# Tile 0 projects k before q and v, POOL's memsets stand around DVE's rounding, and PE runs unread products while it waits

## The chip, the core and the metric

The kernel runs on one core of one Trainium2 chip. A core has a matmul engine (PE, whose weight loads the profile lists as PEld), a vector engine (DVE), an activation engine (ACT), a general engine (POOL), and a queue engine (SP) that here only issues DMAs. Each runs its own list of instructions in order and waits on semaphores for the others. The metric is the device time in microseconds of one execution; the median of three runs is given, beside one profiled execution.

## The reference, cut to what matters

Four layers over 4096 tokens (2 rows of 2048) of 128 features, each followed by a residual add and a normalisation:

```python
x = norm(x + linear_attention(x, Wq, Wk, Wv, Wo, bo))   # 16 heads of 8, chunks of 128 tokens
x = norm(x + int8_linear(x, weight_int8, weight_scale, bias))   # scale from the maximum of all x
x = norm(x + gated_recurrence(x, W, b, ln_w, ln_b))
x = norm(x + mixture_of_experts(x, Wg, W1, W2, W3, Ws1, Ws2, Ws3))

# the attention, for each chunk (phi = elu + 1, mask = lower triangle, state carried on):
A = phi_q @ phi_k.T * mask
num, den = A @ v + phi_q @ S, sum(A) + phi_q . z + EPS
out = num / den;  S = S + phi_k.T @ v;  z = z + sum(phi_k)
```

The change lies wholly in the attention layer, in what is computed for the first 512 tokens.

## The kernel before

The tokens are cut into 8 tiles of 512, and a tile into 4 chunks of 128. The attention runs first over all tiles (`attn_tile`, 32 chunks); a ramp follows, because the int8 layer needs the maximum over everything that the attention gave; the other layers then run tile by tile. Nothing is ordered by a scheduler: each engine's list is written out by hand in its own block, and semaphores join them.

Ahead of the first chunk stands a prologue for tile 0. The steps, with the names of the code:

- PE transposes the four square weights (`weights_turned(0)`, reads `w_nat`) and x (`x_transposed(0, 0)`); ACT copies them out of PSUM as `wT`, `xT` and, rounded to fp32r, `xT_hi`.
- DVE rounds: `wT_hi`, `wT_lo` (`split_turned(0)`, L1079 and L1081), then `xT_lo` (L1254). The last is what the semaphore `xTlo_ready` tells.
- PE projects: `project_v` (four fp32 products, eight records in the trace), `project_q` and `project_k`, each three products of 512 columns (`product3`: hi·hi, lo·hi, hi·lo, the lines L1652, L1653, L1656). q lies in `ps_proj`, bank 5, which the transposes also use; k of tile 0 has bank 4 and v bank 6.
- DVE copies the mask (`causal_spans`, four short copies into `causal_half`). phi is computed by ACT (exp) and DVE (a minimum, then a combined maximum and add): `exp_q`, `qT`; `exp_k`, `kT`.
- `k_heads` is kT masked once for each of four head groups. DVE makes two of the four (`first_heads`), POOL the other two (`split_heads(0, 0)`); the semaphore `kheads_p` reaches 4 when all are there.
- PE transposes kT (`k_transposed`, which needs the bank that q lay in) and ACT copies it as `k_tok` and `k_first` (`front_ktok`). ACT copies v as `v_tok` (`front_v`) and spreads it into `v_own`, 16 small copies in tile 0 (`own_values(0, 0, b)`, four for each b).
- PE spreads three rows over the partitions (`rows_spread`, the product `bank<-rows,ones_row`), computes the scores of chunk 0 (`score(0, ..)`, 32 products), then `key_values(0, ..)`, and transposes x of tile 1 (`x_transposed(1, 1)`). Chunk 0 of `attn_tile(0, 0)` follows: `from_state`, `attend` for two halves, `from_first_half`, then `project_v(1)`, `score(1)`, `key_values(1)`, `project_q(1)`.
- POOL begins with constants (`consts_ready` ends them), then memsets: `v_tok` (both buffers, to one: semaphore `v_ones`), the mask `causal`, `state`, `kv_own`, `k_first`, `v_own` (to zero, with four strips of ones), for buffer 0 and for buffer 1 (`attention_zeros(p)`, semaphores `kfirst_zero` and `vown_set`). After `split_heads(0, 0)` comes `x_low(1)`, which makes `xT_lo` of tile 1 for `project_q(1)`, and then `keep_residual(0, 0)` and the first eighth of the expert weights (`split_weights(0)`), which come by DMA.

The two buffers of a tensor (`v_own[0]`, `v_own[1]`) read alike in the trace.

## Time and profile before

| | us |
|---|---|
| median of 3 runs | 539.54 |
| lowest, highest | 538.26, 539.56 |
| the profiled execution, whole | 539.21 |
| its span of instructions | 537.4 |
| PE busy in the span | 489.7 (91%) |
| DVE busy | 402.4 (75%) |
| ACT busy | 325.3 (61%) |
| POOL busy | 303.0 (56%) |

The rows of a timeline give the start and the duration of a run of like instructions. Products overlap in PE, and their ends are modelled, so the price of a product is read from one start to the next, not from its duration.

### The profile page before, as it was taken

The numbers are of one execution on the slowest core, as the hardware profiler recorded it, in microseconds if no ns is written. First come the engines' busy times: TensorE is split into PE (matmuls) and PEld (weight loads), VectorE is DVE, ScalarE is ACT, GpSimd is POOL, SyncE is SP. The second block draws the span as 40 slices with busy tenths as digits, with TensorE's granted clock in tenths as the row PEclk, the third lists the DMA queues.
The fourth block names the chain that finished last, engine by engine and source line by source line (L and its number), as shares of the span: only waits on it lengthen the run. The fifth ranks groups of instructions, "written<-read, shape, count | busy, mean of one in ns | idle before, by whom it ended". The sixth has DMA issues, their size and how long they took to land. (4 is left out here: it accounts for less than half of the span.)

```text
span 537.4 us, 12660 instructions
## 1 busy us (share of the span) xinstructions
PE 489.7 (91%) x4283; PEld 393.2 (73%) x4283; DVE 402.4 (75%) x1110; ACT 325.3 (61%) x718; POOL 303.0 (56%) x411
## 2 busy tenths in 40 slices
PE   5899999999999687889999999999999999999994
PEld 3788888888887565667777777777677777777783
DVE  4386596696686867776787887887887886888685
ACT  3654765755753326458657657757657757656653
POOL 8443463463563214176576576676676676657563
PEclk9999999999999889999999999999999999999998
DMA  5610000000000000000000000000000000000001
GB/s 140 151 43 1 22 23 3 23 22 3 2 3 3 1 1 2 1 1 0 2 0 2 20 1 1 21 1 2 20 2 1 21 0 2 21 1 1 21 0 40
DMA packets 15077, 8.36 MB, mean 16 GB/s; under 512 B 1603, under 2 KB 15014, under 8 KB 15014
## 3 DMA queue, kind: packets, MB, share of 16 engines
q1 hardware_dynamic: 15014, 7.56, 5.2%
q8 instruction: 34, 0.56, 0.4%
q14 instruction: 29, 0.24, 0.2%
HBM read 5.46 MB, written 2.10 MB: 14 GB/s over the span
## 5 line engine op out<-in xcount | busy, mean ns | idle before, releaser
L1026 POOL TENSOR_TENSOR hid_lo<-hid,hid_hi 128x512 fp32r<-128x512 f32 (+1 forms) x111 | 143.6, 1295 | 96.9 <-ACT hid_hi L732 93.4
L1530 DVE TENSOR_TENSOR gu<-bank0to,w_bc 128x512 f32<-128x512 f32 x88 | 60.6, 689 | 31.6 <-PE bank0to L1656 29.8
L1652 PE MATMUL bank0to<-x3T_hi,w_hi 128*128 128x512 f32 (+1 forms) x192 | 78.5, 409 | 0.0
L1656 PE MATMUL bank0to<-x3T_lo,w_hi 128*128 128x512 f32 (+1 forms) x192 | 75.9, 395 | 0.1
L1653 PE MATMUL bank0to<-x3T_hi,w_lo 128*128 128x512 f32 (+1 forms) x192 | 75.7, 394 | 0.0
L732 ACT ACTIVATE hid_hi<-hid 128x512 fp32r<-128x512 f32 (+1 forms) x112 | 69.9, 624 | 7.3 <-DVE hid L1538 6.0
L1135 DVE TENSOR_TENSOR scores<-bank0to,causal_half 128x768 f32<-128x768 f32 x32 | 30.6, 956 | 45.4 <-PE bank0to L1723 45.3
L1534 DVE TENSOR_TENSOR hid<-gu,bank0to 128x512 f32<-128x512 f32 x64 | 44.0, 687 | 20.0 <-ACT bank0to L721 18.3
L721 ACT ACTIVATE bank0to<-bank0to 128x512 f32<-128x512 f32 x64 | 37.6, 587 | 29.5 <-PE bank0to L1656 29.4
L1652 PE MATMUL bank<-hid_hi,w_hi 128*128 128x512 f32 (+1 forms) x112 | 44.8, 400 | 0.0
L1656 PE MATMUL bank<-hid_lo,w_hi 128*128 128x512 f32 (+1 forms) x112 | 44.4, 397 | 0.1
L1653 PE MATMUL bank<-hid_hi,w_lo 128*128 128x512 f32 (+1 forms) x112 | 44.3, 395 | 0.0
L1656 PEld LDWEIGHTS bank0to<-x3T_lo,w_hi 128*128 128x128 f32 (+1 forms) x192 | 35.8, 186 | 9.3 <-DVE x3T_lo L1460 0.5
L529 ACT ACTIVATE v_own<-v_tok 32x128 f32<-32x128 f32 x128 | 40.5, 316 | 3.0
L1652 PEld LDWEIGHTS bank0to<-x3T_hi,w_hi 128*128 128x128 f32 (+1 forms) x192 | 35.9, 187 | 7.4 <-ACT x3T_hi L700 0.2
L1653 PEld LDWEIGHTS bank0to<-x3T_hi,w_lo 128*128 128x128 f32 (+1 forms) x192 | 36.0, 187 | 7.3
L1723 PE MATMUL bank0to<-qT,k_heads 32*128 32x64 f32 (+1 forms) x1024 | 36.2, 277 | 0.0
L1723 PEld LDWEIGHTS bank0to<-qT,k_heads 32*128 32x128 f32 x1024 | 32.6, 190 | 4.4 <-issue 1.3
L985 POOL TENSOR_TENSOR rstd<-var_eps,minus_half 128x4 f32<-128x4 f32 x27 | 29.5, 1094 | 4.0
L1765 PE MATMUL bank<-scores,v_own 128*36 128x64 f32 (+1 forms) x1024 | 30.0, 213 | 0.0
L1765 PEld LDWEIGHTS bank<-scores,v_own 128*36 128x36 f32 x1024 | 26.5, 117 | 4.7 <-issue 0.3
L888 POOL TENSOR_SCALAR k_heads<-kT,in_quad 128x512 f32<-128x512 f32 x30 | 20.6, 702 | 12.8 <-DVE kT L1114 12.8
(257 smaller groups left out, 1167.5 us busy)
## 6 DMA issues: line engine op xcount, KB each, us to landing
x_cur<-in_L_attn_x_dram SPq DMA_DIRECT2D x8, 256.0 KB, 2.8
out_dram<-x SPq DMA_DIRECT2D x7, 256.0 KB, 2.3
w_ff<-in_L_ffn_W_dram SPq DMA_DIRECT2D x2, 704.0 KB, 5.8
w_ff<-in_L_ffn_W_dram SPq DMA_DIRECT2D x8, 88.0 KB, 3.8
w_ff<-in_L_ffn_Ws_dram SPq DMA_DIRECT2D x2, 176.0 KB, 6.6
w_nat<-in_L_attn_W_dram SPq DMA_DIRECT2D x1, 256.0 KB, 3.4
out_dram<-x SPq DMA_DIRECT2D x2, 128.0 KB, 1.8
w_raw<-in_L_ffn_weight_int_dram SPq DMA_DIRECT2D x1, 128.0 KB, 3.6
```

Of the source, the lines that this page charges most:

```text
L529: nc.scalar.activation(v_own[p][32 * r:32 * r + 32, :, QUADS * b:QUADS * (b + 1), r, 0:D], v_tok[p][32 * b:32 * b + 32, :, r::4, 0:D], ACT ...
L721: nc.scalar.activation(ps_g[j % 3][:], ps_g[j % 3][:], ACT.Silu).then_inc(s["silu_ready"], 1)
L732: nc.scalar.activation(hid_hi[b][0:m], hid[b][0:m], ACT.Copy).then_inc(s["hi_ready"], 1)
L1026: nc.gpsimd.tensor_tensor(hid_lo[b][0:m], hid[b][0:m], hid_hi[b][0:m].bitcast(F32), ALU.subtract)\
L1135: nc.vector.tensor_tensor(scores[:], ps_scores, causal_half[:].unsqueeze(1).to_broadcast([P, QUADS, SCORES]), ALU.mult).then_inc(s["masked ...
L1530: nc.vector.tensor_tensor(gu[j % 2][:], ps_u[j % 2][:], w_bc[p][:], ALU.mult)\
L1534: nc.vector.tensor_tensor(hid[b][:], gu[j % 2][:], ps_g[j % 3][:], ALU.mult)\
L1652: nc.tensor.matmul(o, w1, x_hi, start=first, stop=False)
L1653: nc.tensor.matmul(o, w0, x_hi, start=False, stop=False)
L1656: return nc.tensor.matmul(o, w1, x_lo, start=False, stop=last)
L1723: ins = nc.tensor.matmul(ps_scores[:, g, at:at + span], k_heads[p][rows, 4 * n + b, :, :].rearrange("p r j -> p (r j)"), qT[p][rows, end - ...
L1765: ins = nc.tensor.matmul(ps_numT[rows, end - size:end], v_own[p][:, n, QUADS * b + g, :, :].rearrange("p r d -> p (r d)"), scores[:, g, at ...
```

## The change

On PE, DVE and ACT tile 0 takes k first, then q, then v. On PE `project_k(0)` waits for the two hi operands before its first product and for `xTlo_ready` only before its third. The scores of chunk 0 stand ahead of `rows_spread`. A function `keep_warm(n)` is new: n products of the identity with itself into a part of bank 3 which nothing reads before the scores overwrite it. It stands at three waits: 5 after the constants, 2 after the transposes of x, 9 ahead of `k_transposed`.

On POOL the mask, `v_tok[0]` and the 2304 wide memset of `v_own[0]` come first. POOL then waits for `xTlo_ready`, and after that come the strips of `v_own[0]`, `k_first[0]`, `v_tok[1]`, `state`, `carry`, `keep` and `kv_own`. The zeros of buffer 1 stand behind `split_heads(0, 0)`. POOL also takes eight of ACT's sixteen copies into `v_own[0]` (the semaphore `vown_pool` counts them); DVE makes its second `k_heads` after qT. The semaphore `one_set` is merged into `z_set`.

```diff
@@ ACT @@
-                    act.wait_ge(s["vown_ready"], 16 * (t - 1))
+                    act.wait_ge(s["vown_ready"], 16 * (t - 1) - 8)
+                    if t == 2:
+                        act.wait_ge(s["vown_pool"], 8)
...
             front_x(0)
+            front_k(0)
+            front_q(0)
             front_v(0, 0)
-            front_q(0)
-            front_k(0)
             for b in range(2):
                 own_values(0, 0, b)
             front_ktok(0, 0)
-            for b in range(2, 4):
-                own_values(0, 0, b)
             rows_out()
@@ POOL @@
-            for p in range(2):
-                nc.gpsimd.memset(v_tok[p][:], 1.0).then_inc(s["v_ones"], 1)
-
             for r in range(4):
                 part = causal[32 * r:32 * r + 32, :]
...
+            nc.gpsimd.memset(v_tok[0][:], 1.0).then_inc(s["v_ones"], 1)
+            nc.gpsimd.memset(v_own[0][:], 0.0).then_inc(s["vown_set"], 1)
+            pool.wait_ge(s["vown_set"], 1)
...
+            pool.wait_ge(s["xTlo_ready"], 1)
+            for r in range(4):
+                nc.gpsimd.memset(v_own[0][32 * r:32 * r + 32, :, :, r, D:DV], 1.0).then_inc(s["vown_set"], 1)
+                pool.wait_ge(s["vown_set"], 2 + r)
+            nc.gpsimd.memset(k_first[0][:], 0.0).then_inc(s["kfirst_zero"], 1)
+            nc.gpsimd.memset(v_tok[1][:], 1.0).then_inc(s["v_ones"], 1)
             nc.gpsimd.memset(state[:], 0.0).then_inc(s["state_zero"], 1)
...
-            attention_zeros(0)
-            attention_zeros(1)
...
             split_heads(0, 0)
+            pool.wait_ge(s["v_ready"], 1)
+            pool.wait_ge(s["vown_set"], 5)
+            pool.wait_ge(s["kheads_p"], 4)
+            for b in (2, 3):
+                for r in range(4):
+                    if b > 2 or r:
+                        pool.wait_ge(s["vown_pool"], 4 * b + r - 8)
+                    nc.gpsimd.tensor_copy(v_own[0][32 * r:32 * r + 32, :, QUADS * b:QUADS * (b + 1), r, 0:D],
+                                          v_tok[0][32 * b:32 * b + 32, :, r::4, 0:D]).then_inc(s["vown_pool"], 1)
+            pool.wait_ge(s["vown_pool"], 8)
+            attention_zeros(1)
             x_low(1)
@@ DVE @@
-            def first_heads():
+            def first_heads(part):
...
+            front_k(0, 0)
+            first_heads(0)
             front_q(0, 0)
-            front_k(0, 0)
-            first_heads()
+            first_heads(1)
@@ PE @@
                 pe.wait_ge(s["xTlo_ready"], t + 1)
-                pe.wait_ge(s["wT_split"], 1)
...
-                product3(bank_k(t)[:], wT_hi[:, 1, :], wT_lo[:, 1, :], xT_hi[:], xT_lo[:], True, True).then_inc(s["k_ps"], 1)
+                else:
+                    pe.wait_ge(s["xThi_ready"], 1)
+                    pe.wait_ge(s["wT_split"], 1)
+                product3(bank_k(t)[:], wT_hi[:, 1, :], wT_lo[:, 1, :], xT_hi[:], xT_lo[:], True, True,
+                         None if t else ("xTlo_ready", 1)).then_inc(s["k_ps"], 1)
...
+            def keep_warm(n):
+
+                for _ in range(n):
+                    nc.tensor.matmul(pb[3][:, 0:P], ident[:], ident[:], start=True, stop=True)
+
             pe.wait_ge(s["consts_ready"], 1)
+            keep_warm(5)
             weights_turned(0)
             x_transposed(0, 0)
+            keep_warm(2)
             pe.wait_ge(s["w_tr_copied"], 1)
+            project_k(0)
+            project_q(0)
             project_v(0)
-            project_q(0)
-            project_k(0)
+            keep_warm(9)
             k_transposed(0, 0)
+            score(0, 0, 0, 0)
             rows_spread()
             pe.wait_ge(s["state_zero"], 5)
-            score(0, 0, 0, 0)
```

How PE's list reads from the copies of x to the first key_values, before (`bank<-wT,xT` is v, the lines L1652 to L1656 are q and then k, `bank<-ident,kT` the transposes of k):

```order
L1648 MATMUL bank<-ident,x_cur 128x128 x3
L1688 MATMUL bank<-wT,xT 128x128 [waits xT_ready,w_tr_copied]
L1688 MATMUL bank<-wT,xT 128x128 x3
L1652 MATMUL bank<-xT_hi,wT_hi 128x512 [waits wT_split,xTlo_ready,xThi_ready]
...
L1656 MATMUL bank<-xT_lo,wT_hi 128x512
L1648 MATMUL bank<-ident,kT 128x128 [waits k_ready,q_ready]
L1648 MATMUL bank<-ident,kT 128x128 x3
L1668 MATMUL bank<-rows,ones_row 128x384 [waits wl_rows]
L1723 MATMUL bank0to<-qT,k_heads 128x64 [waits q_ready,masked,kheads_p,state_zero]
```

and after:

```order
L1846 MATMUL bank0to<-ident 128x128 x2
L1668 MATMUL bank<-xT_hi,wT_hi 128x512 [waits wT_split,xThi_ready,w_tr_copied]
L1669 MATMUL bank<-xT_hi,wT_lo 128x512
L1672 MATMUL bank<-xT_lo,wT_hi 128x512 [waits xTlo_ready]
...
L1704 MATMUL bank<-wT,xT 128x128 x3
L1846 MATMUL bank0to<-ident 128x128 x9
L1664 MATMUL bank<-ident,kT 128x128 [waits k_ready,q_ready]
L1664 MATMUL bank<-ident,kT 128x128 x3
L1742 MATMUL bank0to<-qT,k_heads 128x64 [waits masked,q_ready,kheads_p]
```

The projection that feeds the longest tail of other engines' work now comes first, v last, and nine unread products fill the place where PE waited for kT; `rows_spread` has moved behind the scores.

POOL's list from the mask on, after:

```order
L846 MEMSET v_tok 128x576 [waits span_set]
L847 MEMSET v_own 128x2304
L867 MEMSET v_own 32x64 [waits xTlo_ready,vown_set]
L867 MEMSET v_own 32x64 [waits vown_set] x3
L869 MEMSET k_first 128x512 [waits vown_set]
L870 MEMSET v_tok 128x576
L871 MEMSET state 128x768
L872 MEMSET carry 128x1
L873 MEMSET keep 128x4
L874 MEMSET kv_own 128x512
L876 MEMSET keep 128x1 [waits state_zero]
```

and before:

```order
L842 MEMSET v_tok 128x576
L846 AFFINE_SELECT causal<-causal 32x64
L846 AFFINE_SELECT causal<-causal 32x64 [waits span_set] x3
L864 MEMSET state 128x768 [waits span_set]
...
L867 MEMSET kv_own 128x512
L869 MEMSET keep 128x1 [waits state_zero]
L857 MEMSET k_first 128x512
L858 MEMSET v_own 128x2304
L861 MEMSET v_own 32x64 [waits vown_set] x4
L857 MEMSET k_first 128x512 [waits vown_set]
```

The wide memset of `v_own` stood behind `state`, `kv_own` and `k_first`, and now stands ahead of them; what follows it waits for DVE's `xT_lo`. From `k_first` to `kv_own` six memsets stand with no wait between them.

## Rows read from the trace of the kernel before

**Rows 1.** The page, busy time, share of the span and instructions, PE

```profile
PE 489.7 (91%) x4283; PEld 393.2 (73%) x4283; DVE 402.4 (75%) x1110; ACT 325.3 (61%) x718; POOL 303.0 (56%) x411
```

**Rows 2.** Timeline of PE: start, duration, engine, line, operation, tiles, form, count, [idle before]

```profile
5.27 1.09 PE L1648 MATMUL bank0to<-ident,w_nat 128*128 128x128 f32 x4 [5.27 <-DMA w_nat<-in_L_attn_Wo_dram]
...
7.99 2.05 PE L1688 MATMUL bank<-wT,xT 128*128 128x128 f32 x8 [0.78 <-ACT xT L485]
10.71 0.77 PE L1652 MATMUL bank<-xT_hi,wT_hi 128*128 128x512 f32 x1 [0.67 <-DVE xT_lo L1254]
11.27 0.63 PE L1653 MATMUL bank<-xT_hi,wT_lo 128*128 128x512 f32 x1
11.70 0.63 PE L1656 MATMUL bank<-xT_lo,wT_hi 128*128 128x512 f32 x1
...
15.57 1.09 PE L1648 MATMUL bank<-ident,kT 128*128 128x128 f32 x4 [1.97 <-DVE kT L1114]
16.59 1.64 PE L1668 MATMUL bank<-rows,ones_row 1*128 1x384 f32 x2
17.45 2.33 PE L1723 MATMUL bank0to<-qT,k_heads 32*128 32x64 f32 x32
...
24.86 1.11 PE L1688 MATMUL bank<-wT,xT 128*128 128x128 f32 x8
25.89 1.09 PE L1723 MATMUL bank0to<-qT,k_heads 32*128 32x64 f32 x32
...
27.42 0.49 PE L1652 MATMUL bank<-xT_hi,wT_hi 128*128 128x512 f32 x1
```

**Rows 3.** Timeline of DVE, the prologue, and the same cast late in the attention

```profile
7.03 2.25 DVE L1079 CAST wT_hi<-wT 128x512 fp32r<-128x512 f32 x1 [4.22 <-ACT wT L468]
...
9.92 0.68 DVE L1254 TENSOR_TENSOR xT_lo<-xT,xT_hi 128x512 fp32r<-128x512 f32 x1
10.52 2.54 DVE L1128 COPY causal_half<-causal 128x64 f32<-128x64 f32 x4
13.10 0.48 DVE L1099 TENSOR_SCALAR exp_q<-exp_q 128x512 f32<-128x512 f32 x1
13.61 0.69 DVE L1104 SCALAR_TENSOR_TENSOR qT<-bank,exp_q 128x512 f32<-128x512 f32 x1
...
180.82 0.42 DVE L1079 CAST wT_hi<-wT 128x512 fp32r<-128x512 f32 x1
```

**Rows 4.** Timeline of POOL, same columns

```profile
3.95 1.14 POOL L846 TENSOR_SCALAR_AFFINE_SELECT causal<-causal 32x64 f32<-32x64 f32 x4
...
6.98 2.02 POOL L858 MEMSET v_own<- 128x2304 f32 x1
9.05 1.16 POOL L861 MEMSET v_own<- 32x64 f32 x4
10.27 0.53 POOL L857 MEMSET k_first<- 128x512 f32 x1
10.73 2.03 POOL L858 MEMSET v_own<- 128x2304 f32 x1
...
15.71 1.64 POOL L888 TENSOR_SCALAR k_heads<-kT,in_quad 128x512 f32<-128x512 f32 x2 [1.72 <-DVE kT L1114]
23.19 1.26 POOL L853 TENSOR_TENSOR xT_lo<-xT,xT_hi 128x512 fp32r<-128x512 f32 x1 [5.84 <-ACT xT_hi L487]
...
26.59 0.61 POOL L914 CAST w_hi<-w_ff 128x176 fp32r<-128x176 f32 x2
```

**Rows 5.** Timeline of ACT, same columns

```profile
7.74 0.59 ACT L487 ACTIVATE xT_hi<-bank 128x512 fp32r<-128x512 f32 x1
...
14.14 2.70 ACT L529 ACTIVATE v_own<-v_tok 32x128 f32<-32x128 f32 x8
...
17.36 0.58 ACT L517 ACTIVATE k_first<-bank 64x512 f32<-64x512 f32 x1
```

**Rows 6.** Busy times by stretch: us, PE, PEld, DVE, ACT, POOL, granted clock, DMA

```profile
185.30:191.90 6.60, 5.35 (x15) 3.53 (x15) 4.57 (x19) 1.76 (x3) 0.84 (x2) 0.50 0.00 0
```

More of the change, by code:

```diff
@@ L312, in build_program @@
             "wl_square wl_gates wl_int8 wl_rows wl_cols wl_router wl_ff x_loaded out_stored z_set consts_ready "
-            "one_set v_ones state_zero ff_pad_zero w_tr w_tr_copied w8_cast w8T_ready rows_bc_ps rows_bc_ready "
+            "vown_pool v_ones state_zero ff_pad_zero w_tr w_tr_copied w8_cast w8T_ready rows_bc_ps rows_bc_ready "
             "gate_bh_ready quad_ready router_hi router_ready ff_hi ff_split out_rstd out_shift "
@@ L825, in _ @@
             nc.gpsimd.affine_select(out=ident[:], in_=ident[:], compare_op=ALU.not_equal, fill=1.0, base=0,
-                                    pattern=[[-1, P]], channel_multiplier=1).then_inc(s["one_set"], 1)
+                                    pattern=[[-1, P]], channel_multiplier=1).then_inc(s["z_set"], 1)
             nc.gpsimd.affine_select(out=head_of_2[:], in_=head_of[:], compare_op=ALU.is_ge, fill=0.0, base=0,
-                                    pattern=[[-4 * D, QUADS], [-D, 4]], channel_multiplier=1).then_inc(s["one_set"], 1)
-            pool.wait_ge(s["one_set"], 2)
+                                    pattern=[[-4 * D, QUADS], [-D, 4]], channel_multiplier=1).then_inc(s["z_set"], 1)
+            pool.wait_ge(s["z_set"], 5)
             nc.gpsimd.affine_select(out=head_of[:], in_=head_of_2[:], compare_op=ALU.is_ge, fill=0.0, base=D - 1,
-                                    pattern=[[4 * D, QUADS], [D, 4]], channel_multiplier=-1).then_inc(s["one_set"], 1)
-            nc.gpsimd.memset(ones_row[:], 1.0).then_inc(s["one_set"], 1)
-            pool.wait_ge(s["one_set"], 4)
-            nc.gpsimd.memset(minus_magic[:], -MAGIC).then_inc(s["one_set"], 1)
-            pool.wait_ge(s["one_set"], 5)
+                                    pattern=[[4 * D, QUADS], [D, 4]], channel_multiplier=-1).then_inc(s["z_set"], 1)
+            nc.gpsimd.memset(ones_row[:], 1.0).then_inc(s["z_set"], 1)
+            pool.wait_ge(s["z_set"], 7)
+            nc.gpsimd.memset(minus_magic[:], -MAGIC).then_inc(s["z_set"], 1)
+            pool.wait_ge(s["z_set"], 8)
             nc.gpsimd.memset(minus_half[:], -0.5).then_inc(s["consts_ready"], 1)
@@ L1115, in front_k @@
                   .then_inc(s["k_ready"], 1)
-            def first_heads():
+            def first_heads(part):
                 dve.wait_ge(s["k_ready"], 1)
-                for r in range(2):
+                for r in (part,):
                     nc.vector.tensor_scalar(k_heads[0][:, :, r, :], kT[0][:].rearrange("p (q j) -> p q j", j=32),
@@ L1757, in attend @@
             def attend(c, n, p, t, h):
-                if n == 0:
-                    pe.wait_ge(s["vown_ready"], 16 * t + 8 * (h + 1))
+                if n == 0 and t == 0:
+                    pe.wait_ge(s[("vown_ready", "vown_pool")[h]], 8)
+                elif n == 0:
+                    pe.wait_ge(s["vown_ready"], 16 * t + 8 * h)
                 pe.wait_ge(s["masked"], c + 1)
```

## The prediction

> **What bounds the kernel now.** I read the page first, then the timelines of the engines over the first 30 us, where all that changes lies. PE is busy for 91% of the span [rows 1], so what PE gains at its start is worth its full length unless something else comes late. The timeline of PE has two things to see. First, its waits: 0.78 us for xT, 0.67 us for DVE's xT_lo, and 1.97 us for kT, which ends at 15.57 [rows 2]. From there to 24.86, where the projection of v for tile 1 begins, PE never stops. Second, its speed: the 32 score products take 2.33 us at 17.45 and 1.09 us at 25.89, the eight v records 2.05 us at 7.99 and 1.11 us at 24.86 [rows 2]. A step of 512 columns is 0.43 us (11.27 to 11.70), which is 1.2 GHz, and the later speed is 2.4 GHz. So the prologue and all of chunk 0 run at the lower level of the clock, after an engine that had stood still again and again, and the upper one comes near 24.8.
>
> DVE has the reason for the waits. Its cast for wT_hi takes 2.25 us at 7.03 and 0.42 us at 180.82 [rows 3]; POOL's memset of v_own runs from 6.98 to 9.00 [rows 4], and the cast ends 0.28 us behind it. The four copies of the mask, issued at 10.52, are done at 13.06 [rows 3]; POOL's second such memset ends at 12.76 [rows 4]. DVE's phi of q, at 13.10, is therefore late by the memsets.
>
> **The change, part by part.** All times are on the clock of the profiled execution (539.21 us, of which 1.81 lie outside the span of 537.4; it stands 0.33 below the median of 539.54).
>
> *The rounding.* POOL's mask ended at 5.09 with both v_tok memsets ahead of it [rows 4]; mask and one v_tok will end no later, and the wide memset adds 2.02: 7.1 at the most, and 6.6 once the other v_tok (0.5 us) is out of the way. The cast finds POOL idle and takes 0.42: it ends at 7.45, and wT_lo with its wait takes the 0.64 that lie between the cast's end (9.28) and 9.92, hence 8.1. xT_lo then needs xT_hi, which ACT ends at 8.33 [rows 5], so it runs from 8.36 to 9.05, where it ended at 10.60: 1.55 us earlier.
>
> *k first.* PE starts k at 8.5. The first two products take 0.56 and 0.43 (10.71, 11.27, 11.70 in [rows 2]), the third finds xT_lo done, and k is there at 10.1. The exponential is 0.6 of ACT, as its copies are, so DVE could start the minimum at 10.8. A minimum and its combination take 0.51 + 0.69 [rows 3]: kT at 12.05, a k_heads of about 0.5, then q's pair to 13.8, then the last k_heads. POOL's two, 1.64 [rows 4], begin at 12.9 behind its memsets (the v_own strips 1.16, k_first 0.53, v_tok and kv_own as wide, state 0.7: 9.15 to 12.7). All four are there near 14.8, against 17.35 before.
>
> *v last.* At the lower speed q ends near 11.4 and v near 12.9. ACT copies it (0.6), spreads eight pieces (2.70) and then copies k twice, 1.10 from 16.84 to 17.94 before [rows 5]. That gives 17.4, and key_values waits for it. The eight spreads taken off ACT lay behind k_tok and cost nothing there; before and after, PE was busy over them.
>
> *The unread products.* Each of the identity products is two records like those of v, 0.21 us apiece at the lower speed (24.86 and 7.99 have eight such, 2.05 us). Five begin with the constants, before 2.7, and take 2.1 + 0.2: they end ahead of 5.27, when the weights arrive [rows 2]. Two, 0.85 us, end near 8.0, ahead of k at 8.5. Both are free. Nine follow v: 3.8 us at 1.2 GHz, 1.9 at 2.4. They end at 16.7 or, if the upper level comes near 13, at 15. Ahead of them kT and q are ready at 13.8, so they may hold PE up by 1 to 3 us; but key_values waits for ACT until 17.4 anyway, and four transposes (0.5) and the scores (1.09) fit in between. What they are worth is the clock. From 15.57 to 24.86 PE had 9.3 us of unbroken work at the lower level; from the end of the scores, 19.78, to 24.86 it had 5.1 us, which by the two ratios above (0.47 and 0.54) becomes 2.5. So 17.5 + 2.5 = 20.0 to 20.3 for v of tile 1, against 24.86; 2.56 later, at 22.6 to 22.9, comes q of tile 1, against 27.42 [rows 2].
>
> *POOL's new load.* The queue that could not be moved for free is this one. POOL takes eight copies of 32 partitions by 128 elements; no row has that operation. The nearest are the strips of 32x64 at 0.29 each, a cast of 128x176 at 0.31 [rows 4], and ACT's own at 0.34 [rows 5]. I take 0.36 with its wait (nearest to the cast), and 0.29 to 0.6 as ends, the upper one being twice the cast for a strided read. They run from 14.8 to 17.7; attend's second half needs them near 19.4, so they are hidden, with 1.7 us to spare. Behind them now stand the zeros of buffer 1, 0.53 + 2.03 + 1.16 = 3.7 [rows 4], so x_low(1) starts at 21.5 and ends, 1.26 later, at 22.8, where it ended at 24.45 with PE needing it at 27.42. It had 3 us of slack and now has none: q of tile 1 starts at 22.9. That is what ends last, and it gives 27.42 - 22.9 = 4.5 us. With 0.6 for a copy it is 24.8 and 2.6 us.
>
> From there on every tile is the same as before. Sum: 539.21 - 4.4 = 534.8; against the median 535.1. I say 535.0.
>
> **Where a rule and a row differ.** The six memsets from k_first to kv_own stand with no wait between them, from 10.3 to 12.7, and the minimum for k is issued at 10.8 among them. Before, the mask copies were issued at 10.52, k_first ended at 10.80, and the next memset still ran in 2.03 us, as it does alone (2.02), with the copies done only behind it [rows 3, 4]: DVE wasn't let in at that boundary. The Trainium skill, "SBUF — State Buffer", section "SBUF: two separate sides", says that POOL and a DVE operation in a two-port mode take the shared port pair by an exclusive lock, for the length of one instruction, whoever starts first. By that rule the minimum waits for one memset, at most 0.7 us, and the sum stays; by the row it may wait for them all, which is the first rival.
>
> **Rivals.**
>
> *The memsets shut DVE out until 12.7.* The minimum for k ends at 13.1, kT at 13.85, q at 15.6, and kheads_p is 4 at 16.2. POOL's copies end at 19.1, its zeros at 22.8, x_low(1) at 24.1: q of tile 1 at 24.2, a gain of 3.2, 536.0. For it: the row above. Against it: it is one boundary, between memsets that were both queued before DVE asked, and no other in the prologue tells.
>
> *The clock rises late.* Before, it rose after 9.3 us without a pause. The same from 8.5 is 17.8: the nine products end at 16.7, transposes and scores end near 18.8, and rows_spread and the rest take 3.1: v of tile 1 at 21.9, q at 24.4, a gain of 3.0, 536.2. For it: that is what the trace shows. Against: ahead of those 9.3 us PE had stood still for 1.97 us, and before that for 0.67 and 0.78; the new stretch follows seven products that leave hardly a gap from 2.7 on.
>
> *Slower: the unread products on the path at the low clock.* If the clock doesn't rise over them, kT's transposes start at 16.7 in place of 15.57, the same 9.3 us of work follow, and tile 1 begins 1.1 us late: 540.6. The point from which it decides: with the rise at R, v of tile 1 starts at 13 + R/2, which passes 24.86 when R is over 23.7. Against it: 15 us of nearly unbroken work by then.
>
> *The gain is given back.* The ramp runs at a granted clock of 0.50 from 185.3 to 191.9, PE busy for 5.35 of the 6.6 us [rows 6], after the thin end of the attention. Another phase of the clock against the work can lengthen or shorten that stretch; half of 5.35 is 2.7 us at the very most, and 1 is likely. Alone it doesn't cancel 4.4, but together with copies of 0.6 it leaves about 1.5: 538.1, no change.
>
> **How the numbers follow.** A measurement of this kernel tells 0.3%, 1.6 us, from no change. The chances: the forecast, within about 1 us of 535.0, 0.47; one of the two partial cases, near 536.1, 0.30; more than forecast (clock up before v, copies at 0.29), near 533.5, 0.08; given back, 0.08; slower, 0.07. The range must leave out no more than 0.2: I take 533.2 to 537.9, which has the ramp's 1 us on either side of the forecast and of the partial cases. Faster: 0.47 + 0.30 + 0.08 = 0.85, plus 0.01 of the case given back: 0.86. Same: 0.07. Slower: 0.07.
>
> **What would show it.** Right: the cast near 0.42 us, xT_lo done near 9.05, scores in about 1.1 us and begun before 16.7, key_values released by ACT's k_first near 17.4, q of tile 1 near 22.9 and released by POOL's xT_lo. The first rival: a minimum for k of over 1.5 us that ends behind kv_own's memset. The second: transposes of kT near 16.7. Wrong altogether: v of tile 1 no earlier than 23, or tile 1 early and the last tile not.

## The result and the profile after

| | before | changed |
|---|---|---|
| median, us | 539.4 (538.26 to 540.62, 20 runs) | 536.87 (535.83 to 539.39, 20 runs) |
| profiled execution, us | 539.21 | 536.67 |
| its span, us | 537.4 | 534.8 |

The ratio is 0.9960 [0.9948, 0.9971]: faster by 0.4%, just over what a measurement can tell. The direction held and the time lies in the range, but the forecast of 535.0 was 1.9 us too low: 2.5 us came of the 4.4 that were summed (2.2 by the means, 539.39 and 537.23).

The page of the changed kernel, against [rows 1], with the granted clock in 40 slices of 13.4 us, and below it the clock row of the kernel before:

```profile
PE 491.7 (92%) x4315; PEld 395.7 (74%) x4315; DVE 399.2 (75%) x1110; ACT 323.0 (60%) x710; POOL 306.2 (57%) x419
...
PEclk9999999999999679999999999999999999999998
```

```profile
PEclk9999999999999889999999999999999999999998
```

Slices 14 and 15 read 6 and 7 where they read 8 and 8 before, and those will matter. The first slices can't be told apart in this row: it reads 9 in both kernels, though PE's products ran at half speed up to 24.8 before [rows 2]. For the front the distance from one product to the next has to tell the clock. The timeline of PE, against [rows 2]:

```profile
8.22 0.60 PE L1668 MATMUL bank<-xT_hi,wT_hi 128*128 128x512 f32 x1 [0.37 <-ACT xT_hi L487]
8.66 0.40 PE L1669 MATMUL bank<-xT_hi,wT_lo 128*128 128x512 f32 x1
8.89 0.50 PE L1672 MATMUL bank<-xT_lo,wT_hi 128*128 128x512 f32 x1
...
10.82 2.17 PE L1846 MATMUL bank0to<-ident 128*128 128x128 f32 x18
13.87 0.66 PE L1664 MATMUL bank<-ident,kT 128*128 128x128 f32 x4 [0.88 <-DVE qT L1119]
14.83 1.09 PE L1742 MATMUL bank0to<-qT,k_heads 32*128 32x64 f32 x32 [0.30 <-POOL k_heads L892]
...
16.56 0.51 PE L1753 MATMUL bank<-v_tok,k_first 128*128 128x144 f32 x2
...
19.37 1.11 PE L1704 MATMUL bank<-wT,xT 128*128 128x128 f32 x8
...
22.94 0.47 PE L1668 MATMUL bank<-xT_hi,wT_hi 128*128 128x512 f32 x1 [0.75 <-POOL xT_lo L854]
...
176.79 1.55 PE L1786 MATMUL bank<-scores,v_own 128*36 128x64 f32 x32
190.34 5.33 PE L1879 MATMUL bank0to<-w_hi,wT_hi 128*128 128x512 f32 x17
195.51 0.60 PE L1664 MATMUL bank<-ident,x 128*128 128x128 f32 x4
...
527.84 0.67 PE L1664 MATMUL bank<-ident,yT 128*128 128x128 f32 x4 [0.52 <-issue]
```

The end of the front is the predicted one: q of tile 1 starts at 22.94 where 22.9 was said, 4.48 us ahead of [rows 2], and what PE waits for is POOL's xT_lo. From 8.22 to 8.66 a product of 512 columns still took 0.44 us, from 8.66 to 8.89 the next took 0.23. DVE, POOL and ACT, against [rows 3 to 5], in a fence each:

```profile
6.81 0.43 DVE L1094 CAST wT_hi<-wT 128x512 fp32r<-128x512 f32 x1 [3.99 <-ACT wT L468]
...
8.15 0.69 DVE L1269 TENSOR_TENSOR xT_lo<-xT,xT_hi 128x512 fp32r<-128x512 f32 x1 [0.19 <-ACT xT_hi L487]
...
10.13 0.72 DVE L1124 TENSOR_SCALAR exp_k<-exp_k 128x512 f32<-128x512 f32 x1 [0.87 <-ACT exp_k L509]
```

```profile
4.66 2.02 POOL L847 MEMSET v_own<- 128x2304 f32 x1
...
10.51 0.86 POOL L870 MEMSET v_tok<- 128x576 f32 x1
...
13.23 1.55 POOL L892 TENSOR_SCALAR k_heads<-kT,in_quad 128x512 f32<-128x512 f32 x2
14.94 2.80 POOL L940 COPY v_own<-v_tok 32x128 f32<-32x128 f32 x8 [0.17 <-POOL k_heads L892]
...
21.52 1.27 POOL L854 TENSOR_TENSOR xT_lo<-xT,xT_hi 128x512 fp32r<-128x512 f32 x1 [0.18 <-POOL v_own L862]
```

```profile
12.10 2.71 ACT L531 ACTIVATE v_own<-v_tok 32x128 f32<-32x128 f32 x8
...
15.33 0.58 ACT L519 ACTIVATE k_first<-bank 64x512 f32<-64x512 f32 x1
```

The cast takes 0.43 instead of 2.25, and POOL's eight copies take 2.80, or 0.35 each. Now the same places of the kernel before, later in its timeline of PE:

```profile
180.57 0.92 PE L1765 MATMUL bank<-scores,v_own 128*36 128x64 f32 x32
...
193.55 4.21 PE L1850 MATMUL bank0to<-w_hi,wT_hi 128*128 128x512 f32 x17
...
198.46 0.66 PE L1648 MATMUL bank<-ident,x 128*128 128x128 f32 x4 [0.71 <-ACT x L608]
...
530.37 0.67 PE L1648 MATMUL bank<-ident,yT 128*128 128x128 f32 x4 [0.52 <-issue]
```

Row against row, the lead of the changed kernel is 4.48 at q of tile 1, 2.95 at x (198.46 against 195.51) and 2.53 at the last product of the kind. Most of the 1.5 us between the first two went at the end of the attention and in the ramp: the last chunk's 32 products of `attend` took 1.55 for 0.92, and the 17 unread products that both kernels have in the ramp 5.33 for 4.21. Busy times of the changed kernel by stretch give the reason (the granted clock is the third value from the end):

```profile
8.50:175.80 167.30, 159.03 (x2742) 139.26 (x2741) 118.33 (x356) 98.12 (x264) 87.55 (x152) 1.00 0.13 32
175.80:179.20 3.40, 3.40 (x43) 2.98 (x41) 3.17 (x12) 0.00 (x0) 0.77 (x1) 0.51 0.00 0
...
182.60:192.80 10.20, 8.95 (x28) 6.45 (x29) 7.55 (x28) 1.69 (x3) 0.59 (x2) 0.50 0.01 2
```

By the steps of the products the upper level, 2.4 GHz, is there from about 8.6 on, in place of 24.8, and by this view it holds until 175.8. From there the clock is at the lower level, 1.2 GHz, for 3.4 + 10.2 us, against 6.9 before (185.2 to 192.1, around [rows 6]). Whether that is the change's doing, or one execution's luck, two traces can't say.

### The profile page after: what moved, and what is told of

Read it like the earlier page. It is cut to its first block and busy times, and to the rows that moved or that the text cites. A ratio compares the mean times of both kernels' runs of the same rounds, so it can differ in the third digit from the quotient of the medians.

```text
span 534.8 us, 12718 instructions
## 1 busy us (share of the span) xinstructions
PE 491.7 (92%) x4315; PEld 395.7 (74%) x4315; DVE 399.2 (75%) x1110; ACT 323.0 (60%) x710; POOL 306.2 (57%) x419
## 5 line engine op out<-in xcount | busy, mean ns | idle before, releaser
L531 ACT ACTIVATE v_own<-v_tok 32x128 f32<-32x128 f32 x120 | 38.0, 317 | 2.8
L1742 PE MATMUL bank0to<-qT,k_heads 32*128 32x64 f32 (+1 forms) x1024 | 35.0, 273 | 0.3 <-POOL k_heads L892 0.3
L1742 PEld LDWEIGHTS bank0to<-qT,k_heads 32*128 32x128 f32 x1024 | 31.5, 186 | 4.6 <-issue 1.0
L900 POOL TENSOR_SCALAR a_var<-a_mv 128x4 f32<-128x4 f32 x7 | 1.4, 197 | 46.4 <-DVE a_mv L1204 46.4
```

The source lines that it names most:

```text
L531: nc.scalar.activation(v_own[p][32 * r:32 * r + 32, :, QUADS * b:QUADS * (b + 1), r, 0:D], v_tok[p][32 * b:32 * b + 32, :, r::4, 0:D], ACT ...
L1742: ins = nc.tensor.matmul(ps_scores[:, g, at:at + span], k_heads[p][rows, 4 * n + b, :, :].rearrange("p r j -> p (r j)"), qT[p][rows, end - ...
```

## The experiments

Every kernel was timed beside the kernel before, whose median lay between 538.87 and 539.74 in the four sets. Rows of different sets are therefore best compared by their ratios: 0.001 is 0.54 us, and the changed kernel itself stands at 0.9957 to 0.9960. None leaves out a part of the computation; unread products only add work whose result nobody reads. My theory was that the front gains what was predicted and that the rest is lost again where the clock falls late; the rivals, that one part of the change gives less than its term, and that the traced execution of before wasn't a typical one.

| kernel | median, us | mean | runs | ratio to before [95%] | q of tile 1 in its trace |
|---|---|---|---|---|---|
| changed, again | 536.75 | 536.96 | 12 | 0.9957 [0.9942, 0.9973] | 22.75 |
| changed, no unread products | 538.48 | 538.69 | 12 | 0.9989 [0.9976, 1.0002] | 24.89 |
| changed, without the nine | 538.22 | 538.41 | 12 | 0.9977 [0.9964, 0.9990] | 26.14 |
| changed, order v, q, k | 538.60 | 538.47 | 12 | 0.9984 [0.9967, 1.0001] | 25.68 |
| changed, old order of memsets | 537.10 | 537.08 | 8 | 0.9945 [0.9921, 0.9968] | 21.83 |
| changed, x_low(1) first | 535.52 | 535.97 | 6 | 0.9925 [0.9904, 0.9946] | 23.20 |
| before, again | 539.42 | 539.60 | 12 | 0.9993 [0.9980, 1.0007] | 25.99 |
| before, new order of memsets | 538.78 | 538.62 | 12 | 0.9989 [0.9978, 1.0001] | 25.67 |
| before + 13 products | 538.51 | 538.62 | 11 | 0.9985 [0.9973, 0.9998] | 26.50 |
| changed + 13 products | 536.50 | 536.18 | 6 | 0.9942 [0.9925, 0.9959] | 22.80 |
| before + 26 products | 537.86 | 538.14 | 12 | 0.9980 [0.9969, 0.9991] | 27.29 |
| changed + 26 products | 534.49 | 534.53 | 4 | 0.9916 [0.9900, 0.9932] | 22.76 |
| changed, x_low(1) first, + 13 | 534.27 | 534.42 | 6 | 0.9909 [0.9889, 0.9929] | 22.23 |
| the same with old memsets | 535.72 | 535.30 | 6 | 0.9926 [0.9901, 0.9950] | 20.90 |
| changed, x_low(1) first, + 26 | 534.54 | 534.77 | 6 | 0.9920 [0.9899, 0.9941] | 23.50 |
| the same with old memsets | 533.56 | 533.82 | 6 | 0.9903 [0.9886, 0.9920] | 20.92 |

### Is the profiled pair typical?

The changed kernel unaltered, and the kernel before unaltered, each traced a second time.

> The changed kernel once more, unaltered, with a trace of its own. Its first trace has q of tile 1 4.48 us early, the last chunk 4.26 us early, and the end 2.5 us early; PE ran at a granted clock of 0.50 from 175.8 to 179.2 and from 182.6 to 192.8. Theory (the clock falls at the end of the attention, at instants that differ from run to run): the first 30 us come out within 0.1 us of the first trace, q of tile 1 at 22.9, but the stretches at 0.50 begin at other instants, and the whole time moves with how long they are, by 1 us and more. Rival (the change loses its gain in the ramp in a fixed way): the same stretches again, at 175.8 and 182.6 within 0.2 us, and the same end.

> The kernel before, unaltered, for a second trace. In its first trace the weights let PE start at 5.27 and the matmul clock reached its upper level at 24.8, and the changed kernel was measured against that. In the trace with products at its end, whose first 170 us are the same code, PE started at 4.91, the clock rose at 23.3, and chunk 1 came 0.84 us earlier. Theory (the first trace was of an execution with a late rise, so the 4.48 us that I counted at the front are more than the mean): this trace has its rise at another instant, between 21 and 25, and v of tile 1 between 23.2 and 24.9, moving by half of what the rise moves. Rival (the front of before is fixed): 24.86 again within 0.1, and the missing 2 us are lost behind the attention.

The changed kernel repeats itself, in its median, in its front (q of tile 1 at 22.75) and late as well: its second trace has the clock at the lower level from 175.4 to 178.8 and from 182.2 to 192.5, the first trace's two stretches 0.4 us earlier, and ends 0.5 us earlier. The rival's reading came closer here than the theory's, for which the stretches were to move. The times still go with the clock: of the 32 executions in both sets the 15 with a mean granted clock of 0.986 or 0.987 took 535.77 to 537.34 us, the ten at 0.981 or under 537.59 to 539.54.

The kernel before doesn't repeat its front. DVE in its second trace, then POOL:

```profile
6.82 0.52 DVE L1079 CAST wT_hi<-wT 128x512 fp32r<-128x512 f32 x1 [4.01 <-ACT wT L468]
...
11.85 1.34 DVE L1099 TENSOR_SCALAR exp_q<-exp_q 128x512 f32<-128x512 f32 x1 [2.25 <-ACT exp_q L502]
```

```profile
7.00 2.30 POOL L858 MEMSET v_own<- 128x2304 f32 x1
```

The weights arrived a little earlier, and the cast, issued at 6.82 instead of 7.03, got in ahead of the memset at 7.00; now the memset is 0.28 longer instead. In six traces of kernels with this order of memsets the cast takes 0.51 to 0.78, and in the first trace alone 2.25. But xT_lo, done 1.75 us earlier for it, brings the transposes of kT forward by only 0.45, from 15.57 to 15.12: DVE's minimum for q waits for ACT and then takes 1.34 us beside the second wide memset. PE, and the stretches of that second trace:

```profile
15.12 0.63 PE L1648 MATMUL bank<-ident,kT 128*128 128x128 f32 x4 [2.73 <-DVE kT L1114]
```

```profile
15.80:22.60 6.80, 6.80 (x64) 5.56 (x66) 2.40 (x6) 5.16 (x13) 1.37 (x3) 0.50 1.09 157
...
183.10:189.90 6.80, 5.02 (x15) 3.25 (x16) 4.77 (x19) 1.76 (x3) 1.10 (x2) 0.50 0.00 0
207.00:210.40 3.40, 3.32 (x11) 2.33 (x11) 1.92 (x6) 2.91 (x7) 0.00 (x0) 0.50 0.00 0
230.80:234.30 3.50, 3.50 (x13) 2.70 (x11) 2.02 (x4) 1.17 (x3) 2.56 (x2) 0.51 0.02 5
```

The theory held: the clock rose for good at 22.6, and v of tile 1 came at 23.43. q of tile 1 came 1.43 us earlier than in the first trace, and the span was 0.8 longer: the clock was low in three stretches between 183 and 235, in the first trace in one (leaving out the last 4 us of the kernel, in which PE has no work left). So falls of the clock behind PE's thin places belong to both kernels, and an execution's front doesn't fix its time.

### One part undone at a time

**Without the 16 unread products, and without the last nine.**

```diff
             pe.wait_ge(s["consts_ready"], 1)
-            keep_warm(5)
             weights_turned(0)
             x_transposed(0, 0)
-            keep_warm(2)
...
             project_v(0)
-            keep_warm(9)
             k_transposed(0, 0)
```

The second kernel drops only `keep_warm(9)`.

> The changed kernel without any of its 16 unread products; all else stays. Theory (the products give the clock): k starts at 8.2 and the steps of 512 columns are 0.43 us in place of 0.23, v ends 1.5 us later, PE stands still until q is ready near 14, and the scores of chunk 0 take 2.3 us in place of 1.09; v of tile 1 near 23, q of tile 1 near 25.6, so 2.5 us or more of the 4.5 are lost, 539 to 540 in all. Rival (ACT's and POOL's lists decide, the clock is spare): q of tile 1 stays at 22.9 to 23.5, and the time within 0.6 us of the changed kernel.

> The changed kernel with the 5 and 2 unread products but without the 9 ahead of the transposes of kT. Its clock rose at 8.5, before the nine began, and PE then has 3 us of idle time. Theory (the nine keep what the seven bring): the clock falls again between 14 and 18 and chunk 0 runs in part at 1.2 GHz; q of tile 1 1 to 2.5 us later than 22.9. Rival (the first seven are enough): chunk 0 at full speed, the same 22.9, the time within 0.3 us of the changed kernel.

Without any of them 1.7 us of the gain are lost, which is most of it, and q of tile 1 comes at 24.89 (539 to 540 and 25.6 were expected). Without the nine 1.1 us are lost by the ratios (1.5 by the medians, which are of two sets), some 40%, and q of tile 1 comes 3.2 us later, more than the 1 to 2.5 of the theory. With the seven kept and the nine gone, the timeline of PE and the busy times by stretch read:

```profile
13.84 1.12 PE L1664 MATMUL bank<-ident,kT 128*128 128x128 f32 x4 [2.88 <-DVE qT L1119]
14.88 1.93 PE L1742 MATMUL bank0to<-qT,k_heads 32*128 32x64 f32 x32
```

```profile
6.80:13.60 6.80, 3.38 (x20) 2.44 (x18) 5.61 (x12) 4.36 (x11) 4.27 (x12) 1.00 0.79 212
13.60:23.80 10.20, 9.96 (x88) 8.22 (x89) 2.44 (x7) 3.96 (x10) 9.00 (x18) 0.50 1.03 191
```

The clock was up at 6.8 and fell at 13.6, near the end of PE's wait of 2.88 us. The nine, which fill that wait, are what carries the clock into chunk 0: 1.1 to 1.5 us of the time.

**The old order of the projections.**

```diff
-            project_k(0)
-            project_q(0)
             project_v(0)
+            pe.wait_ge(s["wT_split"], 1)
+            project_q(0)
+            project_k(0)
```

(and the same on DVE and ACT; ACT's first copy of v then asks for one memset of v_tok, not two)

> The changed kernel with tile 0's projections, splits and ScalarE's copies back in the order v, q, k; memsets, unread products and POOL's eight copies as changed. If the new order of the projections carries a part of the gain of its own, k arrives some 2 us later at DVE, the last masked copy of the keys' heads ends later than POOL's memsets, q of tile 1 comes 1 us or more later than 22.9 and the median rises to about 538. If POOL's memset train, which ended at 13.1 in the changed kernel, is what its two masked copies of k wait for in either order, the scores begin within half a microsecond of 14.8 and the median stays within 0.5 us of 537.1. I hold the first for the likelier, since k is then the last of three products and kT follows it on DVE: 0.6 against 0.4.

The first reading held: 538.60, by the ratios 1.3 to 1.5 us over the changed kernel (1.7 by the medians of two sets). Its timeline of PE:

```profile
13.61 0.63 PE L1664 MATMUL bank<-ident,kT 128*128 128x128 f32 x4 [1.09 <-DVE kT L1129]
15.44 1.09 PE L1742 MATMUL bank0to<-qT,k_heads 32*128 32x64 f32 x32 [1.19 <-POOL k_heads L892]
```

The scores are only 0.6 us later, but PE waits for 1.09 and 1.19 us, and in this trace the clock is then low from 16.8 to 23.7; q of tile 1 comes 2.7 us later (25.68). So k first moves the scores by little and seems to be worth most of its price through the clock; no run separates the two.

**POOL's memsets of tile 0 in the old places, no wait for xT_lo.**

```diff
             nc.gpsimd.memset(v_tok[0][:], 1.0).then_inc(s["v_ones"], 1)
+            nc.gpsimd.memset(v_tok[1][:], 1.0).then_inc(s["v_ones"], 1)
+            nc.gpsimd.memset(state[:], 0.0).then_inc(s["state_zero"], 1)
...
+            nc.gpsimd.memset(k_first[0][:], 0.0).then_inc(s["kfirst_zero"], 1)
             nc.gpsimd.memset(v_own[0][:], 0.0).then_inc(s["vown_set"], 1)
...
-            pool.wait_ge(s["xTlo_ready"], 1)
             for r in range(4):
```

> The changed kernel with POOL's memsets of buffer 0 in the old order: v_tok, state, kv_own, k_first and then the wide one of v_own, with no wait for DVE. Theory (the wide memset holds DVE's cast): the cast takes 2.0 us or more again, xT_lo ends near 10.4, q is ready near 15.2, POOL's copies begin 0.8 us later and q of tile 1 at 23.7 to 23.9; 0.8 to 1 us slower than the changed kernel. Rival (it is worth the whole 1.55 us by which xT_lo moved): q of tile 1 at 24.5, 1.5 us slower. Third (POOL's k_heads at 13.2 set the pace whatever DVE does): no change.

Nothing is lost: 537.10. In the time the third reading held; that q of tile 1 would come 0.8 to 1.5 us later, as the first two had it, did not. POOL in its trace:

```profile
7.00 2.31 POOL L855 MEMSET v_own<- 128x2304 f32 x1
...
11.64 1.75 POOL L891 TENSOR_SCALAR k_heads<-kT,in_quad 128x512 f32<-128x512 f32 x2 [1.28 <-DVE kT L1128]
13.84 2.79 POOL L939 COPY v_own<-v_tok 32x128 f32<-32x128 f32 x8 [0.45 <-DVE k_heads L1135]
```

The cast got in ahead of the wide memset here too (0.59), and POOL, with no memsets left behind xT_lo, took up k_heads at 11.64 instead of 13.23. q of tile 1 is 1.1 us earlier than in the changed kernel: in this trace the new order of the memsets costs at the front, where it was to save. Late in the kernel its clock is low for the same two lengths as in both traces of the changed kernel, from 174.8 and from 181.6.

**The reverse: the kernel before with only the memsets moved.**

```diff
-            for p in range(2):
-                nc.gpsimd.memset(v_tok[p][:], 1.0).then_inc(s["v_ones"], 1)
...
+            nc.gpsimd.memset(v_tok[0][:], 1.0).then_inc(s["v_ones"], 1)
+            nc.gpsimd.memset(v_own[0][:], 0.0).then_inc(s["vown_set"], 1)
...
+            pool.wait_ge(s["xTlo_ready"], 1)
+            for r in range(4):
...
+            nc.gpsimd.memset(k_first[0][:], 0.0).then_inc(s["kfirst_zero"], 1)
+            nc.gpsimd.memset(v_tok[1][:], 1.0).then_inc(s["v_ones"], 1)
...
-            attention_zeros(0)
-            attention_zeros(1)
...
             split_heads(0, 0)
+            attention_zeros(1)
             x_low(1)
```

> The kernel before with only POOL's memsets in the new order (the first tile's wide ones ahead of the rounding, the rest behind DVE's last rounding, tile 1's zeros behind the splitting of the heads). The prediction's rounding term gives 1.5 us: 538.0. If the late rounding in the first trace of the kernel before was an accident of that execution, the order gives nothing in the median (539.0 to 539.9), and because POOL's memsets end later it may cost a few tenths at the front.

538.78 against 538.87 beside it (means 538.62 and 539.19): 0.1 to 0.6 us, not the 1.55 of the term, and the interval [0.9978, 1.0001] takes in nothing at all.

**x_low of tile 1 ahead of the zeros of tile 1.**

```diff
             pool.wait_ge(s["vown_pool"], 8)
-            attention_zeros(1)
             x_low(1)
+            attention_zeros(1)
```

> The changed kernel with POOL's x_low(1) ahead of the 3.6 us of zeros for buffer 1. Theory (POOL's xT_lo of tile 1 is what comes last at the front): it starts near 19.0, when ACT's xT_hi is there, in place of 21.5, PE's 0.75 us of waiting for it goes, q of tile 1 starts at 22.2, and the time falls by 0.7 us against the changed kernel, unless ACT's first v_own copies of tile 1 (24.5) then wait for the zeros (they end near 23.9). Rival (another wait takes its place, or the time of the ramp decides): no change within 0.3 us.

535.52, 1.2 us under the changed kernel by the medians and 1.7 by the ratios; xT_lo of tile 1 starts on POOL at 19.72 instead of 21.52, and PE's wait for it is gone. In this trace the clock fell once in chunk 0 (16.2 to 19.6), so q of tile 1 stood at 23.20 where 22.2 was expected, and the gain rests on the times of six executions, not on a trace.

### Where the rest went: products in the thin places of both kernels

First 13 unread products in the waits of the last chunk and of what follows it, in both kernels; then 13 more in two waits that stand in every trace from 200 to 231, 1.24 us for x of tile 1 and 2.64 to 2.66 for w8T's product.

```diff
+        TAIL = {(1, "sums"): 3, (1, "attn"): 1, (1, "out"): 2, (0, "sums"): 2, (0, "attn"): 4, (0, "out"): 1}
...
+                for _ in range(TAIL.get((NC - c, place), 0)):
+                    nc.tensor.matmul(pb[5][:, 2 * P:3 * P], ident[:], ident[:], start=True, stop=True)
```

> The kernel before, with 13 unread products of the identity set into PE's waits in the last chunk of the attention and behind it (3, 1, 2 in chunk 31, 2, 4, 1 after it), each of two records of 0.11 us at full clock. Theory (the fall of the clock there costs time in every version): the granted clock falls later or not at all ahead of the ramp, and the time is 0.5 to 1.5 us under the kernel before. Rival (PE's clock in the ramp is hidden by DVE and ACT): no change, within 0.4 us.

> The changed kernel with the same 13 unread products at the end of the attention. Theory (1.7 us of the 4.3 were given back to the clock at the end of the attention, in the last chunk 0.7, in the ramp's own unread products 0.7): with the clock held, the difference to the kernel before with the same products is 3.8 to 4.5 us, and this kernel is at 534 to 535.5. Rival (the gain is lost in the ramp for another reason, a wait that doesn't move): the difference between the two stays near 2.5 us, 536 to 537.

```diff
-                ("out", 15): 4}
+                ("out", 15): 4, ("x1 2", 7): 4}
...
                 for j in range(NJ):
+                    if isinstance(t, int) and (t, j) == (0, 1):
+                        pe.wait_ge(s["hid_ready"], 2)
+                        for _ in range(9):
+                            nc.tensor.matmul(pb[1][:], wT_hi[:, 0, :], w_hi[:, 0:TILE], start=True, stop=True)
```

> The kernel before with the 13 unread products of the last chunk and, new, 13 more: four in PE's wait of 1.24 us ahead of tile 1's transposed x (at 205 to 207) and nine in its wait of 2.64 us ahead of the product of w8T for tile 2 (at 228 to 231), 0.235 us each at the full clock. In the traces in which the granted clock falls behind these two waits it costs some 1.5 to 2 us, in about half of the executions; so the mean goes from 538.6 to about 537.6. If these falls cost nothing in the median, it stays at 538.5.

> The changed kernel with the same 26 unread products in the same places. If what the front gained is given back in low clocks behind the waits from 175 to 230, this kernel keeps it: 534.5 to 535.5, and 2.5 us or more less than the kernel before with the same products. If the front gained no more than 2.5 us over an average execution of the kernel before, the difference of the two stays at 2.4 as it is without any of these products (539.6 against 537.1) and with 13 of them (538.6 against 536.2).

With 13 products both kernels gain about 0.8 us by the means (539.42 to 538.62 and 536.96 to 536.18), and their difference stays at 2.4 (2.0 by the medians). There the theory missed, which had 534 to 535.5 and a difference of 3.8 or more, and its rival's figures came; but the trace shows why that needn't settle it: the clock held through the ramp and was low from 202.9 and from 226.8 instead, 3.4 us each. With 26 the difference grows to 3.4 (medians 537.86 and 534.49; means 3.6 apart), beyond the 2.5 that the rival allowed. The changed kernel with 26, PE and the whole of its trace behind the front:

```profile
175.97 0.92 PE L1788 MATMUL bank<-scores,v_own 128*36 128x64 f32 x32
...
188.36 4.22 PE L1894 MATMUL bank0to<-w_hi,wT_hi 128*128 128x512 f32 x17
```

```profile
7.80:530.10 522.30, 487.46 (x4332) 391.85 (x4332) 397.47 (x1108) 320.12 (x707) 300.40 (x399) 1.00 0.06 15
```

Once up at 7.8 the clock doesn't fall before 530.1, when PE's work is over. The last chunk is 4.60 us ahead of the first trace of before (175.97 against 180.57) and the end 4.9 (spans 532.5 and 537.4): against that trace nothing is given back. Its runs, only four, lie within 0.5 us of each other, where the 20 of the changed kernel spread over 3.6. The kernel before with 26 still has a late clock at the front (in its trace it is low from 14.8 to 25.1) and keeps a spread of 2.5. So the same 26 products are worth 1.1 us in one kernel and 2.0 in the other, each against the kernel before beside it and the changed kernel's own 2.5.

### Versions that beat both

The front's edits and the products together: x_low(1) first with 13 products, the same with the old memsets, and each with 26.

> The changed kernel with x_low of tile 1 ahead of attention_zeros of tile 1 and 13 unread products in the waits of the last chunk and behind it. If the two gains add, 535.0; if the clock only falls at another place instead, 535.5 to 536.5. Against the kernel with the old memset order as well, it tells what that order is worth: 0 to 0.5 us.

> The changed kernel with POOL's memsets of tile 0 in the order of before, x_low of tile 1 ahead of attention_zeros of tile 1, and 13 unread products in the waits of the last chunk and behind it. If the three edits add up as each measured alone (537.1 down by about 0 for the memsets' order, 1.1 for x_low and 1.0 for the products), the median is near 535. If they only change at which instants the granted clock is low, it stays between 535.5 and 537. In the profile q of tile 1 should be at 21.8 or before.

> The changed kernel with x_low of tile 1 ahead of attention_zeros of tile 1 and the 26 unread products. The one without the last 13 had 534.3. If the falls at 202 to 205 and 226 to 229, which its trace shows at a price of 2.1 us together, are what is left of the clock's part: 533 to 533.7. If the clock falls somewhere else instead: 534 to 535.

> As the one before, with POOL's memsets of tile 0 in the order of before as well, so that the keys' heads find POOL free at 11.6 instead of 13. The price of the new order of memsets is 1 us at the front by the two traces; if it comes through, this one has 532.3 to 533; if the front's 1 us is lost to the clock in chunk 0 (where its trace without the last 13 fell by 1.2 us behind a late POOL), it is level with the one before within 0.5 us.

The gains add only in part. With 13 products 534.27 lies under the 535.0 expected, and 535.72 among the figures for a clock that only falls elsewhere; so does 534.54 with 26, whose trace has it low from 16.6 to 20.0. The last is the fastest of all, 533.56, 3.3 us under the changed kernel, with the clock at its upper level from 7.7 to 526.5, the end of PE's work, and q of tile 1 at 20.92; 532.3 to 533 was expected. The 1 us between the two memset orders shows in the pair with 26 products (534.54 and 533.56) and is reversed in the pair with 13 (534.27 and 535.72), and in both pairs the intervals overlap; what that order is worth in the time stays open, its sign included.

The trace of x_low(1) first with 13 products shows a price of the new memset order that no other trace had at this length. DVE and POOL:

```profile
10.15 1.90 DVE L1126 TENSOR_SCALAR exp_k<-exp_k 128x512 f32<-128x512 f32 x1 [0.89 <-ACT exp_k L511]
```

```profile
10.04 0.53 POOL L871 MEMSET k_first<- 128x512 f32 x1
10.50 0.58 POOL L872 MEMSET v_tok<- 128x576 f32 x1
11.02 0.74 POOL L873 MEMSET state<- 128x768 f32 x1
```

The minimum was issued behind k_first's memset and ended at 12.05, when state's was over: three memsets shut it out.

## Why the prediction came out as it did

- *The rounding* is a step that failed. Its durations came true (cast 0.43, xT_lo done at 8.84), but the 2.25 us against which the 1.55 was counted were those of one execution: there DVE's cast was issued 0.05 us behind POOL's memset, in the six other traces of that order ahead of it. Nor does it come through to PE: in the three other traces of before's front xT_lo was done at 8.65 to 8.85 in place of 10.60, and the transposes of kT came at 15.09 to 15.12 in place of 15.57. Measured as an edit of its own the new order gives 0.1 to 0.6 us, and undone in the changed kernel it costs nothing.
- *k first* and *v last*: kT was ready 0.5 us earlier than said, POOL took its k_heads at 13.23 where 12.9 was said. ACT's k_first ended at 15.9 and not at 17.4, so the sign that key_values would be released by it failed: key_values started at 16.56 with no wait. The end didn't move by it, since POOL's queue decides that. Undoing the order costs 1.3 to 1.7 us, in its trace mostly by way of the clock.
- *The unread products*: right in the mechanism. The clock was up by 8.6, in k's first products, earlier than said (near 13); with it the projections and ACT's copies were done earlier, and v of tile 1 came at 19.37 and not 20.0. Their worth in the median is 1.7 us, of which the nine carry 1.1 to 1.5; the term had 2.6 for the clock in chunk 0 (5.1 to 2.5).
- *POOL's new load*: right, and it is why the front came out as forecast though v of tile 1 didn't: 0.35 for a copy (0.36 said), xT_lo from 21.52 (21.5), q of tile 1 at 22.94 (22.9) and released by it.
- *Where a rule and a row differ*: in the profiled trace the minimum for k took 0.72 us and the memset of v_tok 0.86, so it passed at the first boundary, as one instruction's lock would have it. That is the reading of the Trainium skill, "SBUF — State Buffer", section "SBUF: two separate sides", that the shared pair goes to one instruction at a time. Of the nine traces with those memsets and k first, seven agree (0.68 to 0.80), one shows 1.23 and one 1.90: there DVE, though it had asked during the first memset, was let in only behind the second and the third memset. The first rival thus occurs in part, in two of nine; in none were all the memsets ahead of DVE, as its 536.0 had it.
- *The sum* is the second step that failed, and the one that cost most: "From there on every tile is the same as before". The work is the same, the clock isn't. q of tile 1 stands at 27.42, 25.99, 26.50 and 27.29 in four traces of before's front (mean 26.8) and at 22.94, 22.75, 22.80 and 22.76 in four of the changed one (22.8): the front gains 4.0 and not 4.5 (which the sum wrote as 4.4 without a reason). With PE's thin places filled, 3.4 to 3.6 of it reach the end; without, 2.2 to 2.5. So about 0.5 us was the first trace of before, which stands above the mean of the four; its cast isn't the reason, for 27.29 came without that collision, with the clock low until 25.1. Some 0.5 us between the 4.0 and the 3.4 to 3.6 has no cause shown; four traces a side may not tell the mean that closely. And about 1 us was given back where the clock falls between 175 and 235. That last is the rival *the gain is given back*, which had a chance of 0.08 and "1 is likely": its size was right and its chance wrong, for it isn't an event that comes or doesn't but a cost present in the median. The sign "tile 1 early and the last tile not" came in part: 4.48 us at tile 1, 2.53 at the last.
- The slower rival didn't occur: in the four traces of the changed kernel's front the clock was up by 8.6 and stayed up through chunk 0.

What stays open: why these falls cost the changed kernel more than the one before. Between 175 and 235 its two traces have 13.6 and 13.7 us at the lower level, and so has the trace with the old memsets; those of before have 6.9 and 13.7. The mean granted clock of the executions is nearly the same for both kernels, 0.983 and 0.984 for the changed one, 0.982 to 0.985 for before in the four sets, but before's takes in low stretches of its front (6.8 and 10.3 us in two of its four traces) and the changed kernel's four traces have none there: that speaks for more low clock late in the changed kernel, and isn't a proof. The runs show that the cost is there and goes with the products, not which feature of the front brings it.

## What to carry to other kernels

Take a second trace of the kernel before ahead of pricing an edit that removes a collision of two engines: where the two were issued close to each other (here 0.05 us apart), the price may be an accident; here 1.8 us in one trace were 0.1 to 0.6 as an edit. Then follow it to the next wait: 1.75 us on DVE were 0.45 at PE. A gain at the front is worth its length at the end only if the clock there is indifferent to when the work comes; look for the thin stretches behind the edit and fill them in both kernels: here the difference came from 2.5 to 3.4, closer to the 4.0 of the front. Put unread products into waits that stand in every trace.

## What the runs showed of the hardware

- The level of TensorE's clock late in the kernel differs between executions of one kernel: at 0.50 for 3.4 us from 207.0 and from 230.8 in one trace of before, at 1.00 throughout there in another. Falls ahead of dense work cost: 17 products of 512 columns 5.33 for 4.21 us, 32 products of `attend` 1.55 for 0.92.
- DVE's minimum (128x512, in place, with a scalar) against queued memsets of POOL is let in after one, two or three of them: 0.7, 1.2, 1.9 us for the same 0.42 us of work. The memset behind a DVE operation that was let in is 0.28 longer: 0.86 for 0.58, 2.30 for 2.02.
- A copy of 32 partitions by 128 elements with a strided read takes 0.35 us on POOL and 0.34 on ACT.
